# Depthwise 7x7 band matrices loaded by DMA from window rows in DRAM, strided weights, and eight PSUM banks for the blocks

### What is the reference?

```python
def attention(v):                       # L0, 8 heads of 32 channels, q = k = v
    p = einsum('oc,bchw->bohw', W_qkv, v) + b_qkv
    att = softmax(einsum('bhdn,bhen->bhde', ph, ph) * hw ** -0.5)   # 32x32 per head
    out = einsum('bhde,bhen->bhdn', att, ph)
    return einsum('oc,bchw->bohw', W_proj, out) + b_proj

def conv(v):                            # L1, depthwise 7x7, padding 3, stride 1
    idx = (ch * 1337 + kh * 7919 + kw * 2971 + 3 * 104729) % 2048
    signs = bits.astype(float32) * 2.0 - 1.0          # from a second hash of ch, kh, kw
    weight = codebook[idx] * signs
    return depthwise_conv(v, weight) + bias

x = x + attention(_gn(x))
x = x + conv(_gn(x))
```

### What does the change do?

The band matrices are no longer made by TensorE and ScalarE. The codebook is copied 14 times to DRAM and read back in permuted order by 8 strided DMAs (in place of 16 indirect ones by GpSimd), signed, and written out as before. Twenty-eight DMAs place the taps in 64 partitions, twelve ScalarE copies reorder them in image step 1, and 16 DMAs write them, shifted by column, into zeroed window rows in DRAM (`taps_win`, once). From there each block's bands are loaded, 8 windows of columns a block, by DMAs of SP and of ScalarE's queue; what lies outside a window is zeroed once, by the first loads. In `band` four channels are interleaved, so the 128 weights that a product reads from a partition lie 16 bytes apart and not 4. The split into bfloat16 parts, the spread products and the masked copies are gone, and the convolution alternates over two sets of four PSUM banks.

```diff
+PERM_ROW, PERM_COL = HASH_C * 16 % BOOK, HASH_C % BOOK - BOOK
+PERM_TURN, PERM_START, PERM_COPIES = HASH_C * 256 % BOOK, 6 * BOOK, 14
+WI = 4
+FOUR = 4
+FOURS = CB // FOUR
+GROUPS = KINDS * FOURS
+SLOTS = KINDS * ROWS
+CELL = ROWS * FOUR
+REACH = KS + WI - 1
+WINDOWS = [(j, max(WI * j - KS // 2, 0), min(WI * (j + 1) + KS // 2, W)) for j in range(W // WI)]
...
-        band = sb("band", [P, 2, CB * KINDS, P])
-        work = band[:, :, :, :].rearrange("p a k q -> p (a k q)")
+        band = sb("band", [P, 2, KINDS * FOURS, W * ROWS, FOUR])
+        work = band[:, :, :, :, :].rearrange("p a g m c -> p (a g m c)")
...
+        book_sb = slab(B // 2 + 3, 64)[:, 32:32 + BOOK // P]
+        zeros = slab(4, NBLK * WI * ROWS * GROUPS * REACH * CELL // P)
+        placed = slab(6, KS * SLOTS * CB)[0:ROWS * NBLK, :].rearrange("p (d e c) -> p d e c", d=KS, c=CB)
+        cells = slab(7, KS * SLOTS * CB)[0:ROWS * NBLK, :].rearrange("p (g d r c) -> p g d r c", g=GROUPS, d=KS, c=FOUR)
+        ZERO_ROW = GROUPS * W * CELL
...
+        book_turns = nc.dram_tensor("book_turns", (PERM_COPIES, BOOK), F32, kind="Internal").ap()
+        zero_row = nc.dram_tensor("zero_row", (ZERO_ROW,), F32, kind="Internal").ap()
+        taps_win = nc.dram_tensor("taps_win", (NBLK, WI, ROWS, GROUPS, REACH * CELL), F32, kind="Internal").ap()
...
-        SPREAD = bank[0:4]
-        CONV = bank[4:8]
+        CONV = [bank[0:4], bank[4:8]]
...
+        def window_load(eng, k, par, windows, groups=slice(0, GROUPS)):
+
+            for j, first, end in windows:
+                src = taps_win[k, :, :, groups, (first - WI * j + KS // 2) * CELL:(end - WI * j + KS // 2) * CELL]
+                dst = band[WI * ROWS * j:WI * ROWS * (j + 1), par, groups, first * ROWS:end * ROWS, :]
+                eng.dma_start(dst.rearrange("p g m c -> p g (m c)"), src.rearrange("i r g m -> (i r) g m"))\
+                   .then_inc(band_loaded[par], 16)
+
+        SIDES = [(j, a, b) for j, first, end in WINDOWS for a, b in ((0, first), (end, W)) if a < b]
+
+        def first_load(eng, par, groups):
+
+            window_load(eng, par, par, WINDOWS, groups)
+            for j, first, end in SIDES:
+                dst = band[WI * ROWS * j:WI * ROWS * (j + 1), par, groups, first * ROWS:end * ROWS, :]
+                src = zero_row[0:(groups.stop - groups.start) * (end - first) * CELL].partition_broadcast(WI * ROWS)
+                eng.dma_start(dst.rearrange("p g m c -> p g (m c)"), src.rearrange("p (g m) -> p g m", m=(end - first) * CELL))\
+                   .then_inc(band_loaded[par], 16)
+
+        SOON = slice(0, 4096 // (W * CELL))
+        FIRST_LOADS = 2 * (len(WINDOWS) + len(SIDES)), len(WINDOWS) + len(SIDES)
...
-            sp.dma_start(perm, perm_d).then_inc(perm_loaded, 16)
+            sp.dma_start(book_turns, book.rearrange("n o -> o n").to_broadcast([PERM_COPIES, BOOK])).then_inc(book_turned, 16)
...
+            sp.wait_ge(book_turned, 16)
+            for turn in range(P // 16):
+                sp.dma_start(book_sb[16 * turn:16 * (turn + 1), :],
+                             bass.AP(book_turns.tensor, PERM_START + PERM_TURN * turn, [[PERM_ROW, 16], [PERM_COL, 16]]),
+                             allow_slow_non_contiguous=True)\
+                  .then_inc(book_gathered, 16)
+            sp.wait_ge(room_zeroed, 1)
+            for dst, words in ((taps_win.rearrange("k i r g m -> (k i r g m)"), NBLK * WI * ROWS * GROUPS * REACH * CELL),
+                               (zero_row, ZERO_ROW)):
+                sp.dma_start(dst.rearrange("(p n) -> p n", p=P), zeros[:, 0:words // P]).then_inc(pads_zeroed, 16)
             sp.wait_ge(book_signed, 1)
...
+            def place_taps():
+
+                sp.wait_ge(book_stored, 16)
+                sp.wait_ge(room_zeroed, 2)
                 for r in range(ROWS):
...
+                    for t in range(KS):
+                        src = bass.AP(book_wide.tensor, TAP_START + (KS - 1 - t) * TAP_H + (KS - 1) * TAP_W,
+                                      [[CB, NBLK], [-TAP_W, KS], [1, CB]])
+                        sp.dma_start(placed[r * NBLK:(r + 1) * NBLK, :, r + 1 + t, :], src).then_inc(taps_placed, 16)
+
+            def widen_taps():
+
+                sp.wait_ge(cells_ready, 1)
+                sp.wait_ge(pads_zeroed, 2 * 16)
+                for i in range(WI):
+                    for r in range(ROWS):
+                        src = cells[r * NBLK:(r + 1) * NBLK, :, :, :, :].rearrange("k g d r c -> k g (d r c)")
+                        sp.dma_start(taps_win[:, i, r, :, i * CELL:(i + KS) * CELL], src).then_inc(wide_stored, 16)
...
+            load_later(3, 0)
+            place_taps()
+            load_later(4, 1)
+            load_later(5, 2)
+            widen_taps()
+            with sp.Fori(1, (B - 4) // 3) as it:
                 for u in range(3):
                     load_later(it * 3 + (3 + u), u)
             load_later(B - 1, (B - 1) % 3)
-
-            sp.wait_ge(s_done, B)
-            sp.dma_start(spread.bitcast(U16), spread_d).then_inc(spread_loaded, 16)
-
+            sp.wait_ge(wide_stored, WI * ROWS * 16)
+            sp.wait_ge(gram_done, B * 2)
+            first_load(sp, 0, SOON)
+            sp.wait_ge(n_done, B)
+            first_load(sp, 0, slice(SOON.stop, GROUPS))
...
             load_tables(1, 1)
+            sp.wait_ge(x1_done[1], B * 2)
+            sp.wait_ge(sq_summed, B)
+            first_load(sp, 1, slice(0, GROUPS))
...
-            with sp.Fori(0, NBLK // 2 - 1) as it:
-                for u in range(2):
-                    k = it * 2 + u
-                    sp.wait_ge(y_ready, k + 2)
-                    load_shifts(k + 2, u)
-                    sp.wait_ge(sum_ready, k * (CB // QUAD) + CB // QUAD)
-                    load_tables(k + 2, u)
-                    store(k)
+            for k in range(NBLK - 2):
+                sp.wait_ge(y_ready, k + 2)
+                load_shifts(k + 2, k % 2)
+                sp.wait_ge(conv_done, k * (CB // QUAD) + CB // QUAD)
+                window_load(sp, k + 2, k % 2, WINDOWS[0::2])
+                sp.wait_ge(sum_ready, k * (CB // QUAD) + CB // QUAD)
+                load_tables(k + 2, k % 2)
+                store(k)
...
-            pool.memset(gathered, 0.0).then_inc(room_zeroed, 1)
+            pool.memset(zeros, 0.0).then_inc(room_zeroed, 1)
+            pool.memset(placed, 0.0).then_inc(room_zeroed, 1)
...
-            pool.wait_ge(consts_loaded, N_CONST * 16)
-            pool.wait_ge(perm_loaded, 16)
-            for j in range(BOOK // P):
-                if j == GATHERS_FIRST:
-                    power(1)
-                pool.indirect_dma_start(book_sb[:, j:j + 1], None, book,
-                                        bass.IndirectOffsetOnAxis(ap=perm[:, j:j + 1], axis=0))\
-                    .then_inc(book_gathered, 16)
-            pool.wait_ge(book_gathered, BOOK // P * 16)
+            pool.wait_ge(book_gathered, P // 16 * 16)
             pool.tensor_scalar(book_sb[:, TAP_0 % 2::2], book_sb[:, TAP_0 % 2::2], -1.0, None, ALU.mult)\
                 .then_inc(book_signed, 1)
+            power(1)
             power(2)
             square(0, first=True)
-            pieces = [(q, piece) for q in range(PARTS - 1) for piece in range(TAP_PIECES)]
-            for i in range(3, 3 + len(pieces)):
-                power(i)
-                tap_rest(*pieces[i - 3])
-                square(i - 2)
-            with pool.Fori(3 + len(pieces), B) as i:
+            with pool.Fori(3, B) as i:
...
-                    band_copy(0, 0, 0)
-                    copy_out(0)
-                    band_copy(0, 0, 2)
-                    for j in range(1, 4):
+                    for j in range(4):
                         copy_out(j)
...
-                if only(i, 1, 1 + TAP_PIECES):
-                    tap_part((i - 1) // TAP_PIECES)
+                if only(i, 1):
+                    act.wait_ge(taps_placed, ROWS * KS * 16)
+                    for g in range(GROUPS):
+                        t, q = g // FOURS, g % FOURS
+                        ins = nc.scalar.activation(cells[:, g, :, :, :],
+                                                   placed[:, :, t * ROWS:(t + 1) * ROWS, q * FOUR:(q + 1) * FOUR], ACT.Copy)
+                    ins.then_inc(cells_ready, 1)
+                if only(i, 3):
+                    act.wait_ge(pads_zeroed, 2 * 16)
+                    act.wait_ge(wide_stored, WI * ROWS * 16)
...
-            act.wait_ge(sq_summed, B)
-            for f in (0, 2, 3):
-                band_copy(1, 1, f)
-            with act.Fori(1, NBLK // 2) as it:
-                for u in range(2):
-                    k = it * 2 + u
-                    act.wait_ge(conv_done, (k - 1) * (CB // QUAD))
-                    for f in range(FILLS):
-                        band_copy(k, u, f)
+            act.wait_ge(wide_stored, WI * ROWS * 16)
+            for k in range(NBLK - 2):
```

(128 more changed lines are left out.)

5 lines of the change are left out of this document (removed).

### What does the profiler show before the change?

One profiled execution on the slowest core, in us unless ns is written; L12 is line 12 of the kernel. 1 busy time (PEld: TensorE's weight loads), 2 busy tenths in 40 slices (PEclk: granted clock), 3 DMA queues, 4 the chain that ended last, 5 costly groups with the idle time before them and its releaser, 6 DMA issues.

```text
span 564.3 us, 10793 instructions
## 1 busy us (share of the span) xinstructions
PE 505.6 (90%) x3486; PEld 441.8 (78%) x3486; DVE 446.9 (79%) x1134; ACT 352.1 (62%) x843; POOL 243.1 (43%) x125
## 2 busy tenths in 40 slices
PE   3899299837969999999999999779999999999995
PEld 3578187626757788888888887679999999999995
DVE  5887389748968877788778854959999998898985
ACT  2458863965255466645665463457888888888870
POOL 4374157524942654356434653532335225243320
PEclk9999799869979999999999999889999999999998
DMA  7107120202020122202200000011633633437335
GB/s 246 46 1 200 71 77 0 75 0 75 1 75 16 60 74 74 57 17 74 74 0 2 1 0 15 20 39 38 181 102 102 202 96 110 116 94 197 98 102 149
DMA packets 48921, 42.05 MB, mean 75 GB/s; under 512 B 8276, under 2 KB 42656, under 8 KB 48896
## 3 DMA queue, kind: packets, MB, share of 16 engines
q1 hardware_dynamic: 48384, 41.72, 25.3%
q0 software_dynamic: 512, 0.01, 0.1%
HBM read 24.82 MB, written 16.90 MB: 74 GB/s over the span
## 4 chain that ended last, share of the span: by engine, by line
PE 70%; DVE 13%; issue 5%; ACT 5%; POOL 3%; DMA 2%; SPq 1%; DVEq 0%; POOLq 0%; ACTq 0%
PE bank L956 13%; PE bank L1061 11%; PE bank L1063 10%; PE bank L1062 9%; PE bank L939 6%; PE bank L1024 5%; PE bank L888 4%; PE bank L991 3%; DVE back L625 3%; ACT taps L498 2%; PE bank L1015 2%; PE bank L901 2%; DVE bn L649 2%; PE bank L1001 2%; POOL yT L427 2%
## 5 line engine op out<-in xcount | busy, mean ns | idle before, releaser
L505 ACT ACTIVATE band<-bank,edge 128x192 f32<-128x192 f32 x488 | 154.1, 531 | 40.2 <-PE bank L1063 31.3
L460 POOL TENSOR_TENSOR yT<-yT,soft_room 128x2048 f32 (+3 forms) x18 | 68.2, 3794 | 109.3 <-DMA soft_room<-shift_rows 108.5
L1061 PE MATMUL bank<-yT,band 128*128 (+1 forms) x512 | 105.8, 289 | 3.4 <-POOL yT L460 3.4
L1063 PE MATMUL bank<-yT,band 128*128 (+1 forms) x512 | 100.4, 278 | 0.0
L410 POOL TENSOR_TENSOR band<-yT 128x2048 f32 (+1 forms) x14 | 50.6, 3614 | 112.5 <-ACT yT L518 112.5
L1062 PE MATMUL bank<-yT,band 128*128 (+1 forms) x512 | 97.2, 272 | 0.0
L956 PE MATMUL bank<-nt_room,band 128*128 128x256 f32 x352 | 88.4, 392 | 0.5 <-ACT yT L518 0.5
L1061 PEld LDWEIGHTS bank<-yT,band 128*128 128x128 f32 x512 | 78.9, 195 | 5.1 <-issue 3.6
L1062 PEld LDWEIGHTS bank<-yT,band 128*128 128x128 f32 x512 | 79.4, 196 | 0.0
L1063 PEld LDWEIGHTS bank<-yT,band 128*128 128x128 f32 x512 | 79.3, 195 | 0.0
L862 DVE TENSOR_TENSOR yT<-yT,weights 128x512 f32 x64 | 77.1, 1205 | 0.0
(11 more groups left out here) (114 smaller groups left out, 825.5 us busy)
## 6 DMA issues: line engine op xcount, KB each, us to landing
out<-yT SPq DMA_DIRECT2D x15, 1024.0 KB, 5.9
yT<-in_x SPq DMA_DIRECT2D x10, 1024.0 KB, 5.5
band<-in_x SPq DMA_DIRECT2D x5, 1024.0 KB, 5.5
weights<-table_rows SPq DMA_DIRECT2D x16, 256.0 KB, 3.4
soft_room<-shift_rows SPq DMA_DIRECT2D x16, 128.0 KB, 5.9
band<-in_x SPq DMA_DIRECT2D x2, 512.0 KB, 4.6
out<-yT SPq DMA_DIRECT2D x2, 512.0 KB, 3.8
yT<-book_wide SPq DMA_DIRECT2D x12, 49.0 KB
```

The lines of the kernel that those rows point to most:

```text
L460: return pool.tensor_tensor(own, own, shifts[:, u, chans, images].rearrange("p c b -> p b c").unsqueeze(3) .to_broadcast([P, images.stop - ...
L505: ins = nc.scalar.activation(dst, src, ACT.Copy, scale=keep)
L1061: T.matmul(dst[:, c, :, :], band[:, par, ch * KINDS + 1, :], src, start=True, stop=False)
L1063: ins = T.matmul(dst[:, c, :, 0:HG - 1], band[:, par, ch * KINDS, :], src[:, :, 1:HG], start=False, stop=True)
```

### How fast was the old version?

| what | value |
|---|---|
| time, median of 3 | 563.95 us (563.89 to 565.28) |
| profiled execution, time and span | 566.07 us, 564.3 us |
| mean granted TensorE clock | 0.961 |
| busy share of the span: PE, PEld, DVE, ACT, POOL | 90%, 78%, 79%, 62%, 43% |
| stretch 60 to 80 us: PE, DVE, ACT busy, clock | 10.75, 11.41, 12.64 us, 0.74 |
| stretch 100 to 120 us: PE, DVE, ACT busy, clock | 12.13, 8.92, 18.75 us, 0.84 |
| stretch 240 to 280 us (of 40): PE, DVE, ACT busy, clock | 40.00, 31.95, 22.53 us, 1.00 |
| stretch 440 to 460 us: PE, PEld, DVE busy | 19.96, 19.38, 19.07 us |
| DMA there | share 0.42, 123 GB/s (0.50 and 144 GB/s from 460 to 480) |
| one block of the convolution on PE (457.11 to 468.87) | 11.76 us |
| first band fills on DVE (L690), in the chain at 354.75 us | 5.20 us |
| one DMA issue on SP (L311) | 0.43 us |
| last record of PE, of DVE | about 558.1, 560.0 us |

### What happened to the run time?

Change in run time: +27.7%.

The changed kernel takes 721.87 us (median of 4, 720.68 to 723.61) where the kernel before takes 564.62 us beside it: the ratio is 1.277, 95% interval 1.273 to 1.282. Forecast were 524 us.

A forecast was written before the change was run, and what follows sets the result against it. Two stretches were to decide: tap work in the engines' queues in images 1 to 5, and the convolution, bound by VectorE with GpSimd's shifts. 564 - 38 - 5 + 3 = 524 us, between 510 and 545.

The forecast's parts named there:

- the doubling: Convolution: weights 16 bytes apart double the weight loads, block 11.8 to about 22 us, kernel some 690; 0.11 for any slower.
- The attention part: Images 1 to 5: tap conversions and subtractions leave ScalarE and GpSimd; 42.7 us less 5 for copies and DMAs returns 38.
- The pace that the sum used: Attention part: 18.24 us an image; five steps from 51.08 to 184.93 us take 42.7 us more than at that pace.
- The start of the convolution: First band fills leave VectorE (5.2 us), but 44 DMA issues precede the shifts and block 1 loads late: about 3 us lost.
- Still fits: Convolution: band loads of 0.9 MB a block raise the DMA share from some 0.45 to 0.8, within capacity.
- VectorE, kept up by GpSimd's shifts, as the bound of the convolution: Convolution: TensorE loses the spread products, VectorE then bounds; about 5 us gained of its 7.6 us wait.

### Why was the prediction wrong?

The forecast was 524 us with a range of 510 to 545; the kernel takes 721.87, ratio 1.277 (1.273 to 1.282). The main cause is the distance of the weights: a product reads its 128 float32 weights from each partition 16 bytes apart, the weight load takes 330 ns in place of 192, and in the convolution the weight loads had almost no slack (19.38 us busy in 20 before). A block goes from 11.76 to 22.4 us, sixteen of them cost about 170 us. It is shown from both sides: with neighbouring weights and all else of the change in place the changed kernel took 562.4 us, 159 us less; the kernel before with nothing changed but its weights 16 bytes apart took 742.1 us, 176 us more. The source view of the convolution's first product, of the kernel before and then of the kernel after (duration in ns, minimum, median and maximum):

```profile
L1061 PEld LDWEIGHTS bank<-yT,band x414: 186/192/192, 399.9 to 549.8; 128*128 128x128 f32 x138
```

```profile
L1039 PEld LDWEIGHTS bank<-yT,band x430: 329/330/331, 399.9 to 699.7; 128*128 128x128 f32 x144
```

Point by point:

- The step that failed is the price of the strided weights. The prediction put it at nothing: it took the products at their old pace (a block of 11.76 us) and kept the doubling as the strongest rival, inside the chance of 0.11 that it gave to any slower kernel. The mechanism and the price of that rival were right (a block of about 22 us, some 690 us for the kernel; it is 22.4 and 722). No row of the trace before held a product with weights 16 bytes apart, so its old pace was an assumption about an operand that had never been measured, in the one instruction that filled the bound engine. That asked for a much larger chance than one in nine.
- The attention part: forecast was a gain of 38 us, from the conversions of the taps on ScalarE (13.84 us each) and from subtractions on GpSimd that were said to stand ahead of the inverse roots that the images wait for. Measured are 40.8 us (the last image's product starts at 307.80 and not 348.64 us). The size came out, and so did ScalarE's share of the mechanism: in the kernel before, the first conversion stands in the chain and TensorE is idle for 10.57 us behind it. GpSimd's share was read wrongly. GpSimd took the inverse root first, after 12.15 us of idle time, and only then began the subtraction. What came late was a small VectorE instruction that follows the root (line 625 of the kernel before): 0.18 us in twelve of its sixteen instances, and 4.2, 4.2, 7.1 and 7.2 us in the four that began beside a subtraction of 4.3, 4.2, 7.2 and 7.2 us and ended with it. The timelines of GpSimd and VectorE of the kernel before, first and last of the four (start us, length us):

```profile
70.51 1.02 POOL L395 TENSOR_TENSOR columns_room<-columns_room 128x4 f32<-128x4 f32 x1 [12.15 <-DVE columns_room L620]
71.50 4.27 POOL L418 TENSOR_TENSOR yT<-yT,taps 64x1536 f32<-64x1536 f32 x1
...
149.10 7.23 POOL L418 TENSOR_TENSOR taps<-yT,taps 32x1536 bf16<-32x1536 f32 x1
```

```profile
71.63 4.18 DVE L625 TENSOR_SCALAR back<-columns_room 128x32 f32<-128x32 f32 x1
...
149.17 7.20 DVE L625 TENSOR_SCALAR back<-columns_room 128x32 f32<-128x32 f32 x1
```

- Further on the attention part: that the subtraction held this instruction is read from these times, and no run took the parts of the attention's gain apart. The pace that the sum used (18.24 us, from 184.93 us on) begins with the seventh product, which the forecast called the fourth image; the sum is not touched by that. Four of the five slow image steps take 18.2 us now, and the first 19.9, 1.6 us more, where 5 were set aside for the small copies and the wait for 28 DMAs. The twelve copies took 2.33 us on ScalarE and began without a wait for DMA; the chain of that step does not pass through them but through a VectorE instruction that took 2.30 us there and takes 0.16 in the median.
- The start of the convolution: forecast were 3 us lost, net. It was much more. Forty-four DMAs stand before the shifts, and block 1 waits for its own 22, of which 14 write zeros: TensorE stood for 24.8 us. With neighbouring weights, leaving the loads of zeros out took the kernel from 562.4 to 540.7 us. This term was mis-sized: the loads of zeros alone cost 21.7 us there, against 3 us net forecast for the whole start.
- "Still fits": the DMA share was forecast at 0.8 of full in the convolution. In the changed kernel it is 0.67, since the slow products stretch the time. Once the products are fast (neighbouring weights) it is 1.12, and the engines are full: 0.90 MB a block come as DMAs into 16 partitions each, at 107 to 123 GB/s, where the store of a block from 128 partitions goes at 350. The estimate took bytes at the rate of the old mixture. With about the same bytes and packets aimed at all 128 partitions the share fell from 1.16 to 0.73 and the time from 540.7 to 525.9 us; with no band loads behind the first two blocks the time is 522.0.
- VectorE, kept up by GpSimd's shifts, as the bound of the convolution: right once the strided weights, the loads of zeros and the band loads are out (98.75 us busy in 100, 522.0 us), and without effect in the kernel as changed, where VectorE waits 221.9 us.

So the account of the changed kernel, taken off in this order: 721.9 us as it is; 562.4 with neighbouring weights; 540.7 without the zeros as well; 525.9 with the band loads aimed wide; 522.0 without them. The differences hold in this order; while TensorE is slowed by its weights, DMA has time to spare, and taking the band loads out first should gain less. That was not run. The eight banks were not tried by themselves; they were in place in every one of these runs.

Could the DMA writes into the buffer be what slows the weight loads? Three things speak against it. With neighbouring weights and every DMA in place the load takes 192 ns. In the changed kernel itself, from 326 to 342 us, the DMA share is 0.02 and the channel takes 1.40 us all the same; and in the kernel before with the weights 16 bytes apart nothing writes the bands by DMA.

### What carries over to other kernels?

Before a layout changes the distance of elements that TensorE loads as weights, look whether the weight load has slack in that stage, and if the trace has no instruction with that distance, measure one: here 8 bytes between float32 weights cost next to nothing (197 ns for 192) and 16 doubled the time of the products. Work moved to DMA is not priced by bytes and packets alone: here a full share at a low rate (1.16 at 187 GB/s) went with targets of 16 partitions, and about the same bytes and packets in another shape needed a share of 0.73. Work of setting up that sits in the queues of a software pipeline costs the steps behind it, and taking it out returned nearly all of that (40.8 of 42.7 us). Which engine was held is read from lengths of instructions as well as from waits: a small instruction that is suddenly 20 or 40 times as long shows it.

### What did the runs show of the hardware?

- The float32 weight load of 128 columns takes 192 ns with weights 4 bytes apart, 197 at 8 and 330 at 16. The Trainium skill, page "SBUF — State Buffer", section "Door 1: The DMA port swizzle", says that reads within one 16-byte line run at full rate and that two hits a line are needed to hide the latency; by that rule, the trace agrees: two float32 weights share a line at 8 bytes, none at 16. The same section puts the stride that is free at 4 float32; 4 float32 are the 16 bytes that cost 330 ns here, and the measurement decides. Whether it is the line or the distance that counts was not told apart (12 bytes, or 16-bit weights, were not run).
- The strided load does not follow TensorE's clock. Neighbouring weights: a channel takes 0.67 us and a weight load 192 ns at full clock, and 1.28 us (365.26 to 366.54 us of the kernel before) and 333 ns at a granted clock of 0.50, which is the lower level, 1.2 GHz. Weights 16 bytes apart: 1.40 us and 330 ns at both, as the two rows below show, of the kernel after, from 327.0 to 332.1 us, where the granted clock was 0.50.

```profile
329.33 0.70 PE L1039 MATMUL bank<-yT,band 128*128 128x128 f32 x2
...
330.73 0.70 PE L1039 MATMUL bank<-yT,band 128*128 128x128 f32 x2
```

- DMAs whose target is 16 neighbouring partitions filled the DMA engines at some 107 to 123 GB/s, with packets of about 550 bytes; the same number of packets and a little more bytes, spread over 128 partitions, left room (214 GB/s at a share of 0.73). The Trainium skill, page "SBUF — State Buffer", section "Door 1: The DMA port swizzle", says that the rate of a DMA depends on how many of 16 ports its partitions reach; 16 neighbouring partitions reach 4, and a quarter of the page's 435 GB/s is an estimate of 109 GB/s for one such DMA. The size agrees with the trace, the step to it is open: the eight band loads of a block are issued from two queues within about 4 us, land 6 to 10 us later, and aim at different ports, so by the same rule they should together go faster than one; their rate together stayed at that of one, and no run shows why.
